# GpSimd's share of the state products, the layer-norm shifts on ScalarE, and a third gather buffer

**Trace summary.** The page is one execution under the profiler, slowest core; times in us unless marked ns, Lnnn a source line. Parts: engine busy times, 40 slices in busy tenths (PEclk is TensorE's granted clock), DMA queues, the critical chain, the costliest instruction groups (busy, mean ns, idle before and its releaser), DMA issues.

```text
span 1729.0 us, 23259 instructions
## 1 busy us (share of the span) xinstructions
PE 1371.7 (79%) x5849; PEld 824.1 (48%) x5890; DVE 1355.4 (78%) x2399; ACT 1055.6 (61%) x2193; POOL 1356.4 (78%) x885
## 2 busy tenths in 40 slices
PE   5777754425998898889988998898888797999990
PEld 3666543312443344334433443344334476998970
DVE  3888841111999999999999999999998757557777
ACT  2566511114667776777677667766775465887873
POOL 2566566753999999899999999999999377777575
PEclk8999955557999999999999999999998999999995
DMA  5434243334483412331233223322530413555544
GB/s 150 128 96 127 84 85 59 45 42 155 134 262 130 142 62 91 129 141 62 83 137 134 69 82 138 132 71 79 179 118 18 137 54 104 161 159 155 144 107 135
DMA packets 195131, 195.44 MB, mean 113 GB/s; under 512 B 22520, under 2 KB 174008, under 8 KB 190776
## 3 DMA queue, kind: packets, MB, share of 16 engines
q1 hardware_dynamic: 172280, 168.95, 30.1%
q0 software_dynamic: 22784, 25.71, 7.3%
HBM read 137.26 MB, written 59.80 MB: 114 GB/s over the span
## 4 chain that ended last, share of the span: by engine, by line
DVE 38%; PE 24%; issue 20%; POOL 10%; ACT 3%; DVEq 2%; DMA 2%; SPq 1%; POOLq 0%; ACTq 0%; another core or an unknown queue 0%
DVE hst L1780 23%; POOL dbx L820 5%; DVE prod L1800 3%; PE bank L1364 3%; PE bank L1457 2%; PE bank L1470 2%; PE bank L1454 2%; PE bank L1481 2%; PE bank L1480 2%; POOL xe L761 2%; PE bank L1319 1%; PE bank L1210 1%; DVE nm L1696 1%; PE bank L1202 1%; PE bank L1445 1%
## 5 line engine op out<-in xcount | busy, mean ns | idle before, releaser
L820 POOL TENSOR_TENSOR dbx<-u,ball 128x1024 f32<-128x1024 f32 x256 | 604.6, 2394 | 3.1 <-POOL u L857 2.8
L1780 DVE TENSOR_TENSOR_SCAN hst<-bank,dbx 128x512 f32<-128x512 f32 x512 | 591.3, 1202 | 8.7 <-POOL dbx L820 4.6
L1364 PE MATMUL bank<-prod,ident 128*128 128x512 f32 x1024 | 492.1, 615 | 42.0 <-DVE prod L1800 37.9
L1035 ACT ACTIVATE bank<-dt,aneg 128x511 f32<-128x511 f32 x512 | 345.5, 687 | 189.2 <-DVE hst L1780 187.1
L1364 PEld LDWEIGHTS bank<-prod,ident 128*128 128x128 f32 x1024 | 198.3, 197 | 271.0 <-issue 199.3
L1800 DVE TENSOR_TENSOR prod<-hst,bank 128x1024 f32<-128x1024 f32 x192 | 233.7, 1217 | 20.2 <-DVE hst L1780 15.9
L829 POOL TENSOR_TENSOR prod<-hst,call 128x1024 f32<-128x1024 f32 x64 | 151.6, 2369 | 36.6 <-DVE hst L1780 36.6
L887 POOL DMA_INDIRECT yg<-expert_rows,row_of x128 | 124.7, 974 | 49.7 <-issue 38.1
L1319 PE MATMUL bank<-x2T,inc 128*128 128x512 f32 x256 | 115.9, 595 | 0.0
L875 POOL DMA_INDIRECT sorted_rows<-x3b,row_of x80 | 80.0, 1000 | 27.4 <-issue 23.8
L1348 PE MATMUL bank<-parts,sel_c 128*128 128x512 bf16 x152 | 58.7, 388 | 53.2 <-DVE prod L1800 52.6
(11 more groups left out here) (299 smaller groups left out, 2889.5 us busy)
## 6 DMA issues: line engine op xcount, KB each, us to landing
ball<-b_rows SPq DMA_DIRECT2D x32, 2048.0 KB, 7.1
call<-b_rows SPq DMA_DIRECT2D x16, 1024.0 KB, 9.5
xr<-sorted_rows SPq DMA_DIRECT2D x44, 256.0 KB
expert_rows<-yu SPq DMA_DIRECT2D x44, 256.0 KB, 2.5
sorted_rows<-blank SPq DMA_DIRECT2D x2, 4096.0 KB
xg_rows<-xg SPq DMA_DIRECT2D x16, 320.0 KB, 2.5
xt<-in_x SPq DMA_DIRECT2D x16, 256.0 KB, 2.9
xT<-in_xT SPq DMA_DIRECT2D x16, 256.0 KB, 3.1
```

What stands on the lines that cost most here:

```text
L820: gp.tensor_tensor(dbx[n % NDB][:, :, :], u[s.par][:, :, :], ball[:, n:n + 1, :].to_broadcast([P, NH, SEQ]), ALU.mult).then_inc(dbx_rdy, 1)
L1035: act.activation(da_ps[h][:, 1:SEQ], dt_[s.par][:, h, 1:SEQ], ACT.Exp, scale=aneg[:, h, n:n + 1]).then_inc(da_rdy, 1)
L1364: last = mm(y_ps[:, h, :], ident[:, :], from_[:, h, :], start=False, stop=(n == NS - 1), skip_group_check=True)
L1780: dve.tensor_tensor_scan(h_of[:, h, :], da_ps[h][:, :], dbx[n % NDB][:, h, :], 0.0, ALU.mult, ALU.add).then_inc(scan_rdy, 1)
```

**Old kernel.**

| what | value |
|---|---|
| median of 3 runs | 1730.58 us |
| profiled execution, its own time | 1730.68 us |
| span of its trace | 1729.0 us |
| TensorE busy | 1371.7 us, 79% |
| VectorE busy | 1355.4 us, 78% |
| ScalarE busy | 1055.6 us, 61% |
| GpSimd busy | 1356.4 us, 78% |
| mean granted TensorE clock | 0.911 of full speed |

**Computes.**

```python
# first expert layer
buf = zeros((E, C + 1, h)).at[e_s, slot].set(x[t_s])
gu = einsum('ech,ehi->eci', buf[:, :C], w_gate_up)
expert_out = einsum('eci,eih->ech', silu_and_mul(gu), w_down)
routed = zeros_like(x).at[t_s].add(expert_out[e_s, slot] * gate)
...
# state-space layer
dA = exp(einsum('bld,dn->bldn', dt, A))
dBx = (dt * x)[..., None] * B[:, :, None, :]
def step(h, inp):
    dA_t, dBx_t, C_t = inp
    h = dA_t * h + dBx_t
    y = einsum('bdn,bn->bd', h, C_t)
    return (h, y)
...
def layernorm(x):
    return (x - mean(x)) / sqrt(var(x) + 1e-5)
```

**Change tried.** GpSimd multiplies states 2, 6 and 10 in place of 1, 4, 7 and 10, and does so one slot later in its own order, behind the next input product; TensorE adds them one slot later too. VectorE multiplies thirteen states; since thirteen is odd, `turn` picks the buffer by sequence and state. The shifts of the layer norms (minus the mean times the inverse deviation, 128 x 4) move from one VectorE operation to four ScalarE operations of one column each, with a wait for them; the factor of the root of D is taken out of the sums and squares and put into `scale_of`. The first expert layer has three `xe` buffers; its loops over groups on GpSimd, TensorE and VectorE are unrolled.

```diff
-ON_POOL = (1, 4, 7, 10)
+ON_POOL = (2, 6, 10)
+NXE = 3
...
+def turn(s, n):
+
+    return (s.off * ND + place(n)) % 2
...
-            xe = [eb(f"xe{p}", [P, EG, XGW]) for p in range(2)]
+            xe = [eb(f"xe{p}", [P, EG, XGW]) for p in range(NXE)]
...
                 if ahead:
+                    gp.wait_ge(xe_got[ahead.par], ahead.half(16 * EG))
                     take_indices(ixg, ahead, ixg_rdy)
...
-            for i in (0, 1):
+            for i in range(NXE):
+                need(gp, xe_got[i % 2], 16 * EG * (i // 2))
                 take_indices(ixg, Seq(0, i), ixg_rdy)
...
-            with gp.bass.Fori(0, E0 // EG // 2 - 1, engines=(gp.engine,), hint_back_edge=True) as j:
-                for i in (0, 1):
-                    group(Seq(j, i), Seq(j, i + 2))
-            group(Seq(0, E0 // EG - 2), None)
-            group(Seq(0, E0 // EG - 1), None)
+            for i in range(E0 // EG):
+                group(Seq(0, i), Seq(0, i + NXE) if i + NXE < E0 // EG else None)
...
-                gp.tensor_scalar(r[:, :], var[:, :], LN_EPS, None, ALU.add).then_inc(done, 1)
-                gp.wait_ge(done, s.at(3, 1))
+                gp.tensor_scalar(r[:, :], var[:, :], 1.0 / D, LN_EPS, ALU.mult, ALU.add).then_inc(done, 1)
+                gp.wait_ge(done, s.at(2 + TT, 1))
...
-                    if s and n in ON_POOL:
-                        weigh_c(s, n)
+                    if s and n - 1 in ON_POOL:
+                        weigh_c(s, n - 1)
...
+            def shift_of(n, shift, r, s, done):
+                act.wait_ge(done, s.at(2 + TT, 2))
+                for k in range(TT):
+                    act.activation(n[:, k:k + 1], shift[:, k:k + 1], ACT.Identity, scale=r[:, k:k + 1]).then_inc(done, 1)
+                act.wait_ge(done, s.at(2 + TT, 2 + TT))
+
             def front(s, n):
                 if n == 0:
-                    act.wait_ge(f_rs, s.at(3, 3))
+                    shift_of(nm1, shift1, rs1, s, f_rs)
...
                     if m and n == 6:
-                        act.wait_ge(m_rs, m.at(3, 3))
+                        shift_of(nm2, shift2, rs2, m, m_rs)
...
-                    if s and n - 2 in ON_POOL:
-                        add_state(s, n - 2)
+                    if s and n - 3 in ON_POOL:
+                        add_state(s, n - 3)
...
-            def shift_of(n, shift, r, s, done):
-                dve.wait_ge(done, s.at(3, 2))
-                stt(n[:, :], shift[:, :], ROOT_D, r[:, :], ALU.mult, ALU.mult).then_inc(done, 1)
...
-                    h_of = hst[2 if n in ON_POOL else k % 2]
                     if s:
+                        h_of = hst[2 if n in ON_POOL else turn(s, n)]
...
-                    if m and n == 6:
-                        shift_of(nm2, shift2, rs2, m, m_rs)
-                    if f and n == 0:
-                        shift_of(nm1, shift1, rs1, f, f_rs)
...
-                        tt(prod[k % 2][:, :, :], h_of[:, :, :], over_h(cb_ps[k % 2]), ALU.mult).then_inc(prod_rdy, 1)
+                        tt(prod[turn(s, n)][:, :, :], h_of[:, :, :], over_h(cb_ps[turn(s, n)]), ALU.mult).then_inc(prod_rdy, 1)
```

More of the change, by code:

```diff
@@ L41 @@
 LN_EPS = 1e-5
-ROOT_D = 128 ** 0.5
 BATCH = (6, 6, 4)
@@ L760, in gather @@
             def gather(s, k):
-                gp.indirect_dma_start(xe[s.par][:, k, :], None, xg_d[:, :], bass.IndirectOffsetOnAxis(ixg[s.par][:, k:k + 1], 0)
+                gp.indirect_dma_start(xe[s.off % NXE][:, k, :], None, xg_d[:, :], bass.IndirectOffsetOnAxis(ixg[s.par][:, k:k + 1], 0)
                                       ).then_inc(xe_got[s.par], 16)
@@ L835, in iteration @@
                         gp.wait_ge(scan_rdy, NB * NS * NH)
+                        gp.wait_ge(pprod_rdy, NB * NP)
                         for k in range(2):
@@ L1020, in sums @@
                 for k in tiles:
-                    act.activation(spill[:, k, :], src[:, k, :], ACT.Identity, scale=-1.0 / (D * ROOT_D), accum_out=shift[:, k:k + 1]
+                    act.activation(spill[:, k, :], src[:, k, :], ACT.Identity, scale=-1.0 / D, accum_out=shift[:, k:k + 1]
                                    ).then_inc(done, 1)
@@ L1026, in squares @@
                 for k in range(TT):
-                    act.activation(spill[:, k, :], src[:, k, :], ACT.Square, bias=shift[:, k:k + 1], scale=1.0 / ROOT_D,
+                    act.activation(spill[:, k, :], src[:, k, :], ACT.Square, bias=shift[:, k:k + 1],
                                    accum_out=var[:, k:k + 1]).then_inc(done, 1)
@@ L1057, in iteration @@
                         act.wait_ge(op_mm, m.at(1, 1))
-                        need(act, m_rs, m.at(3))
+                        need(act, m_rs, m.at(2 + TT))
                         need(act, st_x3[m.par], m.half(16))
@@ L1064, in iteration @@
                         act.wait_ge(ld_s[ahead.par], ahead.half(16, 16))
-                        need(act, f_rs, ahead.at(3))
+                        need(act, f_rs, ahead.at(2 + TT))
                         sums(rin[ahead.par], spill, shift1, range(0, 2), f_mv)
@@ L1278, in group @@
                 for k in range(EG):
-                    last = pe.transpose(bank[2][:, tile(k)], xe[s.par][:, k, 0:D], ident[:, :])
+                    last = pe.transpose(bank[2][:, tile(k)], xe[s.off % NXE][:, k, 0:D], ident[:, :])
                 last.then_inc(xeT_mm, 1)
@@ L1296, in group @@
                 last.then_inc(dn_mm, 1)
-            with pe.bass.Fori(0, E0 // EG // 2, engines=(pe.engine,), hint_back_edge=True) as j:
-                for i in (0, 1):
-                    group(Seq(j, i))
+            for i in range(E0 // EG):
+                group(Seq(0, i))
             def front(s, n):
@@ L1347, in spread_c @@
                 need(pe, prod_rdy, s.at(ND, k - 1))
-                mm(cb_ps[k % 2][:, :], sel_c[:, n, :], parts[s.par][:, :], start=True, stop=True).then_inc(cb_rdy, 1)
+                mm(cb_ps[turn(s, n)][:, :], sel_c[:, n, :], parts[s.par][:, :], start=True, stop=True).then_inc(cb_rdy, 1)
             def skip_term(s):
@@ L1361, in add_state @@
                     pe.wait_ge(prod_rdy, s.at(ND, k + 1))
-                    from_, done = prod[k % 2], y_mm
+                    from_, done = prod[turn(s, n)], y_mm
                 for h in range(NH):
@@ L1666, in group @@
                 for k in range(EG):
-                    dve.tensor_copy(ge[:, k:k + 1], xe[s.par][:, k, bass.ds(s.at(EG, D + k), 1)]).then_inc(ge_rdy, 1)
+                    dve.tensor_copy(ge[:, k:k + 1], xe[s.off % NXE][:, k, bass.ds(s.at(EG, D + k), 1)]).then_inc(ge_rdy, 1)
                 dve.wait_ge(se_rdy, s.at(1, 1))
@@ L1688, in _ @@
             group(Seq(0, 1))
-            with dve.bass.Fori(1, E0 // EG // 2, engines=(dve.engine,), hint_back_edge=True) as j:
-                for i in (0, 1):
-                    group(Seq(j, i))
-            def shift_of(n, shift, r, s, done):
-                dve.wait_ge(done, s.at(3, 2))
-                stt(n[:, :], shift[:, :], ROOT_D, r[:, :], ALU.mult, ALU.mult).then_inc(done, 1)
+            for i in range(2, E0 // EG):
+                group(Seq(0, i))
             over_h = lambda b: b[:, :].rearrange("p (h t) -> p h t", h=1).to_broadcast([P, NH, SEQ])
```

**Effect.** Faster: a run takes 1.7% less time than it did.

With the change the kernel takes 1701.77 us (median of 4 runs, 1697.18 to 1702.63) against 1731.12 us before (median of 4 runs): a ratio of 0.9825, 95% interval 0.9804 to 0.9846. The span of the profiled execution fell from 1729.0 to 1699.9 us, by 29.1 us.

What follows compares the result with a forecast made beforehand. GpSimd's queue was taken to limit the first expert layer and VectorE the state-space layer. From 1730.6 us, minus 8.5 and minus 15 (23 gained, 8 paid by ScalarE) gave 1707; predicted 1708 us, range 1697 to 1721.

Steps and rivals of the forecast that it cites:

- two gaps in GpSimd's queue: First expert layer: GpSimd idles 6.93 us before the first scatter and 3.50 us before the last group; third buffer gives minus 8.5 us.
- VectorE sets the pace, GpSimd doesn't: State-space layer: VectorE never waits long, 16.6 us idle before its product in 600; relieving GpSimd buys little by itself.
- 8 us for ScalarE: State-space layer: eight tiny ScalarE operations and a wait make the next decay factor late, 0.5 us a sequence, 8 us in all.
- The rest of the state-space sum: State-space layer on VectorE: shifts leave, one product comes; net minus 1.4 us a sequence, minus 23 us over sixteen.
- moving the shifts counted as 2.8 us in its own right: State-space layer: the two small shifts cost VectorE 29.6 us in 21, 2.8 us a sequence, and leave it.
- plus 1.4 us a sequence: State-space layer: VectorE gets one product more, 1.22 us plus about 0.15 us of turnaround.

**Why the prediction was right, and where its steps missed.**

**What set the gain.** The kernel became 29.4 us faster by the medians. In the trace 9.5 us are the first expert layer's, whose groups took 112.9 in place of 122.4 us. The state-space layer gave 18.8 us over fifteen sequences, whose period fell from 57.87 to 56.62 us, and 4.4 us in its first one. The main cause of the measured outcome is VectorE's work and its order in the state-space layer: two shifts left it, one product came, and no new wait took the place of the shifts. The product landed ahead of the gate `xc` of the second convolution half, where VectorE would otherwise have waited for ScalarE's tanh, and TensorE reached that half of the convolution earlier. In the steady part this adds up from start to start on VectorE: the shifts took 0.60 and 1.99 us of 57.88, a state with a product takes 3.66 us and one without 2.23, and 57.88 - 2.59 + 1.43 = 56.72 us, which is the distance of two gates `y` after the change (985.27 to 1041.99 us). Fifteen times 1.16 us are 17.4 of the 18.8 us; the rest lies in some longer early sequences of the trace of before. TensorE's granted clock rose as well between 500 and 1250 us, from 0.98 to 1.00 of full speed, but VectorE had waited for TensorE only 2.0 us in those 750.

**Right: the first expert layer.** The forecast was 8.5 us, from two gaps in GpSimd's queue. The third gather buffer alone, with its loops unrolled, shortened the stage by 9.4 us, and that kernel took 1719.4 us against 1732.6; 2.2 us of this difference are an earlier start of the stage in its trace, over code that is the same.

**Right: VectorE sets the pace, GpSimd doesn't.** With GpSimd's three later products alone, without the shifts' move, the kernel took 1750.5 us against 1732.6, since VectorE has one product more. GpSimd's former waits for scans, 25.8 us in 600, turned into 40.9 us of waits for squares, and no kernel's VectorE waited for GpSimd's inputs in the steady part, at three products or at four.

**Missed in size: 8 us for ScalarE.** The forecast let the shifts' eight small operations delay the decay factors by 0.5 us a sequence. After the change VectorE waited for ScalarE 0.3 us in 750. The four operations of one shift take 0.84 us in all; what covers them wasn't tested. The rest of the state-space sum, minus 23 us over sixteen sequences, came out as 18.8 + 4.4 = 23.2 us. So this step's 8 us, less 2.5 us lost behind the last gate, are most of what separates 1708 from 1701.8 us.

**Missed in mechanism: moving the shifts counted as 2.8 us in its own right.** The forecast took the two halves of the change as separate terms, minus 2.8 us (from start to start the shifts took 2.59) and plus 1.4 us a sequence. They aren't separate. With the shifts moved alone the period fell by only 57.87 - 57.09 = 0.78 us (0.9 us without a single standstill of 5.2 us in that trace) and the kernel took 1720.0 us: the large shift had stood ahead of the gate of the second convolution half while ScalarE computed its tanh, and without it VectorE waited there 1.44 us a sequence. Alone, the three parts give 0.69%, 0.72% and minus 0.99%, in sum 0.42%; together they give 1.75%. The wait is about as large as the missing 1.3% (15 times 1.44 us are 1.25%), and the whole change doesn't have it. With GpSimd's three states at 4, 7 and 10 in place of 2, 6 and 10 the kernel took 1730.3 us, against 1701.8, and the wait came back at 1.24 us a sequence. Two things remove it in the change. VectorE multiplies state 4 between the two gates and is free for the second one 7.64 us after the first, not 6.57. TensorE adds one state between its two halves of the convolution and not three, so the tanh ends after 6.41 us, not 7.94. By these readings either would do nearly alone; no run separates them. The sum of the forecast came out because nothing of the wait is left. That was luck in the choice of states: the forecast didn't look at this gate, and for states 4, 7 and 10, which took 1730.3 us, the same sum would have given the same 1708.

**Unforeseen: 2.5 us behind the last gate.** From there to the end the trace of before took 1729.0 - 1356.4 = 372.6 us and that of after 375.1. All six other kernels took between 374.7 and 376.1 us there, so it is the trace of before that is short, and nothing says that the change did it. The stretches at the start of the second expert layer, before and then after (us, then busy us of PE, PEld, DVE, ACT and POOL, then the granted clock, DMA share and GB/s):

```profile
1370.00:1380.00 10.00, 9.57 (x46) 6.15 (x45) 5.82 (x12) 7.23 (x11) 4.80 (x5) 0.97 0.88 294
```
```profile
1338.00:1348.00 10.00, 9.57 (x36) 5.23 (x35) 4.23 (x11) 5.48 (x8) 4.53 (x5) 0.79 0.85 281
```

TensorE was busy for 9.57 us in both, but did 46 matmuls at a granted clock of 0.97 of full speed, nearly all of the time at 2.4 GHz, and 36 at 0.79, with a larger part of it at 1.2 GHz. Whether that is where the 2.5 us went isn't shown. In both traces it had been little used in the ten microseconds ahead of that (3.08 and 2.88 us busy), while the rows of the second router were computed.

**What to carry to other kernels.**

When an engine is busy 97% of a stage, as VectorE was here (583 of 600 us), and you take an operation from it, look at what the next operation on it waits for and when that would be ready: the operation may have been covering a wait of its own length, and the gain is only what is left. With two changes to the same engine's order, run each alone: here one alone gave a third of what it took off the engine and the other alone cost 1%, and together they gave four times the sum of the three parts' shares. Which state or tile is moved to another engine can matter more than how many: three products at states 4, 7 and 10 in place of 2, 6 and 10 cost 28.5 us. Look at the order of every engine that such a choice moves, here TensorE's additions as well as VectorE's products.

**What the runs showed of the hardware.**

The tanh's gate, of the same kind but with one input in PSUM, always took 0.66 to 0.69 us. The Trainium skill, "SBUF — State Buffer", section "🔬 SBUF: two separate sides", has the rule: a VectorE operation with two SBUF inputs and a GpSimd operation that reads SBUF exclude each other, and the second blocks until the first has ended. The trace agrees, with the ends 0.02 to 0.03 us apart.

GpSimd's records (the durations that the profile gives) grew with the change, the input products' mean from 2386 to 2569 ns and its state products' from 2354 to 2678, while the work didn't slow: four input products that start at 900.10 us are followed by the next operation at 909.38, which is 2.32 us each. The records overlap there. The Trainium skill, "Perfetto Trace Analysis", section "GPSIMD Engine Instruction", advises to time such operations by the distance of their starts; here the two readings differ by a tenth.
